# A whole decoder layer on one core: the stages' ends overlapped with the next stages' first steps

## The chip, the core and the metric

The kernel runs on one core of a Trainium2 chip. A core has five engines with an instruction stream each: TensorE (PE, matrix products and transposes), VectorE (DVE), ScalarE (ACT), GpSimd (POOL) and SyncE (SP, here a DMA queue). They meet only through semaphores. SBUF holds 128 partitions of on-chip memory; PSUM takes what Tensor writes. The metric is the time of one execution on the device in microseconds, as the median of several runs.

## What is computed

One decoder layer on x [64, 128, 128]: 64 sequences of 128 tokens with 128 features, each of its three parts behind a layer norm and added to x. Cut to what matters:

```python
def reference(x, ctx, mask, ...):
    x = x + latent_attention(layernorm(x))         # 16 heads, causal, rope, clip at 80
    x = x + cross_block(layernorm(x), ctx, mask)
    x = x + moe(layernorm(x))
    return x

def latent_attention(x):
    c_q, c_kv = x @ W_DQ, x @ W_DKV                          # 32 latents
    Q = concat(c_q @ W_UQ, rope(c_q @ W_QR))                 # 8 + 4 per head
    K = concat(c_kv @ W_UK, rope(x @ W_KR)); V = c_kv @ W_UV
    return softmax(causal(clip(Q K^T)) / sqrt(12)) V @ W_O

def cross_block(x, ctx, mask):                               # ctx [64, 120, 128]
    x = layer_norm(x + mha(x, x), g1, b1)                    # self attention, K serves as V
    x = layer_norm(x + mha(x, ctx, mask), g2, b2)            # cross attention
    return layer_norm(x + gelu(x @ ffW1 + ffb1) @ ffW2 + ffb2, g3, b3)

def moe(x):                                                  # 16 experts, the best 6
    gate = top6(softmax(x @ router_w.T + router_b)), normalised
    return sum_e gate[:, e] * (x @ expert_w[e])
```

## The kernel before

Activations stay in SBUF: X holds the residual, Y the input and output of the cross block, T the transposed tokens of the last stage. Each engine has its instructions written out by hand, in the same software pipeline, and each value is handed over by a named semaphore ("signal").

- **Latent attention**: 32 pairs of sequences (`NP`). In step g of `latent_attention` every engine works on six pairs at once: norm of g+3, projection of g+2, split of the projection and its transposes for g+1, scores and exponentials of g (`soft`), values of g-1, and output of g-2 (`outp`: transposes of O, the product with W_O, and Vector's sum into X, signal `took`). The functions are `pe_mla`, `act_mla`, `dve_mla`, `pool_mla`.
- **Self and cross attention**: again in pairs, 32 for self and 32 for cross in one pipeline of 64 (`pe_pair` and its like): norm g+3, projection g+2, scores g+1 (for the maximum that Vector takes), transposed scores and exponentials g, values g-1, transposes of the output g-2, output product and the norm behind it g-3 (on GpSimd: six operations, signal `done`). A step has four score slots, `slot(0)` to `slot(3)`. A step can be issued in two parts.
- **MLP**: 16 quads of sequences (`NQ`): `mlp_steps`. Step s does the transposes of quad s+1, the hidden and the output product of s, the norm behind it of s-1, and of s-3 the transposes of the normed tokens (into T) and the router's logits.
- **MoE**: 64 sequences. The gates of a tile of 4 sequences take 14 small Vector stages (`gate_stages`) and an exponential on ScalarE (`moe_exp`). Of the 16 expert products of a sequence ScalarE scales 8, which GpSimd adds in pairs, and Vector takes the other 8, one operation each (`moe_dve`, L1270).

What orders the work around the change is the order in the five blocks at the kernel's end (`@block.vector` and so on, from L1287): calls of the step functions for ranges of steps, and waits between the stages. The latent steps run from -3 to 33, and the first pair steps stand between the last of them. The MLP starts when all pairs are done, and the gates when the last logits are there. At the start Tensor raises 43 semaphores by 16 (`LEAD`; L1359), so that waits for "step minus something" are on positive numbers, and GpSimd does the same for 33. GpSimd clears V and writes its ones behind the first norm (L1449). Tensor transposes the mask and the router's weights (L1371) before the first xn.

## Time and profile before

| | |
|---|---|
| median of 3 runs | 1388.69 us (1387.67 to 1390.15) |
| profiled execution | 1381.39 us, its span 1379.3 us |
| busy, share of the span | Tensor 1226.4 us (89%), Vector 1183.0 (86%), ScalarE 980.8 (71%), GpSimd 805.0 (58%) |
| granted Tensor clock, mean | 0.977 |

The page cuts the span into 40 slices of about 34.5 us. Each digit is the busy share in tenths; the clock row is the granted Tensor clock in tenths of full speed:

```profile
PE   5888898877899899999999999995999969999998
DVE  5899999986899999998888888883687869999998
ACT  4788888874788888888888888884454436565564
PEclk9999999997999999999999999998999979999999
```

The slices with a lower clock digit are the 10th, the 28th and the 33rd, near 310, 950 and 1120 us: latent to self attention, cross attention to MLP, MLP to MoE. Times below are in us from the start of the span, and line numbers are those of the kernel before (in the changed kernel a line stands 1 to 4 further down in the step functions).

### The profile page before, as it was taken

The numbers are of one execution on the slowest core, as the hardware profiler recorded it, in microseconds if no ns is written. First come the engines' busy times: TensorE is split into PE (matmuls) and PEld (weight loads), VectorE is DVE, ScalarE is ACT, GpSimd is POOL, SyncE is SP. The second block draws the span as 40 slices with busy tenths as digits, with TensorE's granted clock in tenths as the row PEclk, the third lists the DMA queues.
The fourth block names the chain that finished last, engine by engine and source line by source line (L and its number), as shares of the span: only waits on it lengthen the run. The fifth ranks groups of instructions, "written<-read, shape, count | busy, mean of one in ns | idle before, by whom it ended". The sixth has DMA issues, their size and how long they took to land.

```text
span 1379.3 us, 51122 instructions
## 1 busy us (share of the span) xinstructions
PE 1226.4 (89%) x19272; PEld 819.7 (59%) x19272; DVE 1183.0 (86%) x2999; ACT 980.8 (71%) x1912; POOL 805.0 (58%) x1255
## 2 busy tenths in 40 slices
PE   5888898877899899999999999995999969999998
PEld 3666666655677777777777777774455543333333
DVE  5899999986899999998888888883687869999998
ACT  4788888874788888888888888884454436565564
POOL 6888888861266666654444344445233327676666
PEclk9999999997999999999999999998999979999999
DMA  8100000000000000000000000000000000000000
GB/s 180 59 3 2 3 3 3 3 2 2 3 4 3 2 3 3 3 6 14 17 16 15 17 14 17 14 7 2 1 1 0 0 1 14 18 18 18 18 17 24
DMA packets 26108, 18.92 MB, mean 14 GB/s; under 512 B 3905, under 2 KB 23345, under 8 KB 25905
## 3 DMA queue, kind: packets, MB, share of 16 engines
q1 hardware_dynamic: 25024, 15.83, 4.4%
q8 instruction: 153, 2.51, 0.8%
q14 instruction: 51, 0.41, 0.1%
q10 hardware_dynamic: 880, 0.17, 0.1%
HBM read 11.80 MB, written 4.19 MB: 12 GB/s over the span
## 4 chain that ended last, share of the span: by engine, by line
PE 36%; DVE 22%; issue 21%; POOL 12%; ACT 6%; POOLq 1%; DVEq 1%; DMA 0%; ACTq 0%
DVE V L1270 8%; PE B L232 5%; PE SS L982 4%; PE B L1004 4%; DVE negm L745 3%; PE PB L580 2%; PE PB L261 2%; PE PB L298 2%; PE B L561 2%; ACT QKT L733 2%; POOL r L888 2%; POOL rstdc L843 2%; DVE O L1249 2%; PE PB L301 2%; PE B L287 2%
## 5 line engine op out<-in xcount | busy, mean ns | idle before, releaser
L745 DVE TENSOR_REDUCE negm<-SS 128x8 bf16<-128x1024 f32 (+1 forms) x256 | 302.2, 1180 | 36.1 <-PE SS L518 34.2
L880 POOL TENSOR_TENSOR r<-r,mvc 128x256 f32<-128x256 f32 x64 | 39.3, 614 | 207.1 <-DVE mvc L830 207.1
L526 PE MATMUL SS<-mT,sel 32*128 32x128 bf16 (+1 forms) x2048 | 150.4, 223 | 0.9 <-ACT T L662 0.9
L530 PE MATMUL SS<-QKT 32*128 32x128 f16 (+1 forms) x2048 | 143.1, 215 | 0.0
L1236 POOL TENSOR_TENSOR P<-P 128x512 f32<-128x512 f32 x64 | 81.1, 1267 | 67.8 <-ACT P L1221 67.8
L518 PE MATMUL SS<-QKT 32*128 32x128 f16 (+1 forms) x2048 | 100.7, 215 | 17.9 <-DVE negm L745 8.8
L530 PEld LDWEIGHTS SS<-QKT 32*128 32x128 f16 (+1 forms) x2048 | 109.6, 111 | 0.0
L526 PEld LDWEIGHTS SS<-mT,sel 32*128 32x128 bf16 (+1 forms) x2048 | 106.0, 110 | 1.9 <-ACT T L662 1.6
L518 PEld LDWEIGHTS SS<-QKT 32*128 32x128 f16 x2048 | 72.2, 92 | 45.2 <-DVE negm L745 30.8
L1221 ACT ACTIVATE P<-B,gate 128x128 f32<-128x128 f32 x256 | 70.4, 413 | 34.9 <-PE B L1195 34.9
L369 DVE SCALAR_TENSOR_TENSOR P<-P,causal 128x1024 f32<-128x1024 f32 x64 | 86.1, 1366 | 0.0
L369 DVE SCALAR_TENSOR_TENSOR T<-T,causal 128x1024 f32<-128x1024 f32 x64 | 84.9, 1347 | 0.0
L662 ACT ACTIVATE T<-SS,maskbias 120x1024 f32<-120x1024 f32 x64 | 71.6, 1119 | 16.6 <-PE SS L530 14.0
L662 ACT ACTIVATE P<-SS,maskbias 120x1024 f32<-120x1024 f32 x64 | 71.6, 1118 | 15.1 <-PE SS L530 13.0
L1221 ACT ACTIVATE P<-SS,gate 128x128 f32<-128x128 f32 x256 | 69.4, 382 | 14.2 <-PE SS L1195 14.1
L665 ACT ACTIVATE P<-SS 128x1024 f32<-128x1024 f32 x64 | 65.9, 1029 | 12.7 <-PE SS L530 12.4
L665 ACT ACTIVATE T<-SS 128x1024 f32<-128x1024 f32 x64 | 65.9, 1029 | 10.9 <-PE SS L530 10.8
L1201 PE MATMUL PB<-w_e,P 128*128 128x512 f32 x128 | 61.6, 604 | 10.2 <-DVE V L1270 10.2
L549 PE MATMUL B<-T,V 128*32 128x128 f32 (+1 forms) x2048 | 69.6, 276 | 0.5 <-ACT OT L671 0.5
L549 PE MATMUL B<-P,V 128*32 128x128 f32 (+1 forms) x2048 | 69.6, 276 | 0.0
L733 ACT ACTIVATE QKT<-PB 128x1024 f16<-128x1024 f16 x64 | 65.1, 1017 | 0.6 <-PE PB L636 0.6
L947 POOL TENSOR_SCALAR ve<-mv 128x4 f32<-128x4 f32 x16 | 3.7, 230 | 104.2 <-DVE mv L1045 104.2
(218 smaller groups left out, 3902.5 us busy)
## 6 DMA issues: line engine op xcount, KB each, us to landing
out_dram<-O SPq DMA_DIRECT2D x64, 64.0 KB, 1.5
cx<-in_ctx SPq DMA_DIRECT2D x32, 120.0 KB, 2.2
mask_rows<-in_mask_Bx1xS2x_bk SPq DMA_DIRECT2D x1, 960.0 KB, 13.9
X<-in_x SPq DMA_DIRECT2D x2, 256.0 KB, 3.2
w_f<-in_L_xattn_ffW SPq DMA_DIRECT2D x2, 256.0 KB, 3.2
gb<-in_L_xattn_g SPq DMA_DIRECT2D x3, 64.0 KB, 4.3
gb<-in_L_xattn_b SPq DMA_DIRECT2D x3, 64.0 KB, 5.7
id<-in_c_ident SPq DMA_DIRECT2D x1, 64.0 KB, 2.0
```

Of the source, the lines that this page charges most:

```text
L369: v.scalar_tensor_tensor(z, z, P_LO, causal[:].unsqueeze(1).broadcast_to([128, 2 * NG, 128]), ALU.max, ALU.min).then_inc(m["clip"].sem, 1)
L518: mm = pe.matmul(SS[:, j % 2, h, 0:nk], QKT[r, 1 - p, b, 0, h, :], QKT[r, 1 - p, b, 1, h, 0:nk], start=not cross(1), stop=(not cross(1) or ...
L526: pe.matmul(SS[0:nkt, 2 + j % 2, h, :], sel[r, NG * bt + h, 0:nkt], mT[r, :], start=True, stop=False)
L530: mm = pe.matmul(SS[0:nkt, 2 + j % 2, h, :], QKT[r, p, bt, 1, h, 0:nkt], QKT[r, p, bt, 0, h, :], start=False, stop=True)
L549: mm = pe.matmul(B2[32 * c:32 * c + 32, b * 256 + g2 * 128:b * 256 + (g2 + 1) * 128], V[0:nk, (p4 + 3) % 4, 8 * b + 4 * g2 + c, 16 * i:16 ...
L662: act.activation(o, src, ACT.Exp, bias=maskbias[:, bass.ds(2 * (s - NP) + b, 1)], scale=SCALE_X).then_inc(pa["exp"].sem, 1)
L665: act.activation(o, src, ACT.Exp, scale=SCALE_X).then_inc(pa["exp"].sem, 1)
L733: act.activation(QKT[:, p, 1].rearrange("r t g k -> r (t g k)"), B0h.rearrange("r t g k -> r (t g k)"), ACT.Copy).then_inc(pa["qkB"].sem, 1)
L745: v.tensor_reduce(negm[:, 2 * u:2 * u + 2, NG * b:NG * b + NG], SS[:, 0:2, :, 0:nk], AX, ALU.max, negate=True).then_inc(pa["max"].sem, 1)
L1221: ins = act.activation(sc[:, m % 2, x, :], bank(m % 2, ex // 4)[:, ex % 4 * D:(ex % 4 + 1) * D], ACT.Copy, scale=gate[:, m // QW % 3, m % ...
L1236: po.tensor_tensor(padd[:, b2], sc[:, b2, 0:4], sc[:, b2, 4:8], ALU.add).then_inc(e["p1"].sem, 1)
L1270: v.scalar_tensor_tensor(total, src, gate[:, s % 3, b, x:x + 1], (X[:, n, :], psum3[:, b2])[x] if x < 2 else total, ALU.mult, ALU.add).the ...
```

## The change

The step functions stay, but for three things: the output part of a latent step can be issued in two parts (the transposes of OT and the reciprocal, then the rest), GpSimd's copy of a self attention's xn into Y moves into the second part of a pair step, and V is cleared in halves. The blocks at the end are ordered anew:

- start: SyncE raises the 43 semaphores of the pair stage, between the loads of X and those of the later weights. W_KR, the mask and the router's weights get a semaphore of their own, and so do the selector and the causal table, which are loaded behind the second part of X. The transposes of the mask and the router stand behind latent step -2. GpSimd clears the first half of V before the first norm and the second behind it.
- latent to self attention: pair step -3 (the norm of the first self attention rows) stands before latent step 30 rather than behind it. The last output (step 33) is cut: its first part, then the second half of pair step -1 and the first half of pair step 0, then its second part and the wait for the last sum, then the second half of pair step 0.
- cross attention to MLP: GpSimd copies the first quads, and MLP step -1 stands in the middle of pair step 63, MLP step 0 in the middle of pair step 65.
- MLP to MoE: six products of the first two sequences stand behind MLP step 16, gate tile 0 before step 16 and inside step 17, tile 1 behind step 17. ScalarE's exponential of tile 0 stands before step 16, and its first sequence behind step 17.

```diff
@@ sync
-            for dst, name in ((nsin[:], "c_nsin"), (psin[:], "c_psin"), (sel32[:], "c_sel"), (cosT[:], "c_cos"),
-                              (causal[:], "c_causal")):
+            for dst, name in ((nsin[:], "c_nsin"), (psin[:], "c_psin"), (cosT[:], "c_cos")):
...
+                if k == 2:
+                    sp.dma_start(sel32[:], a["c_sel"]).then_inc(s_late, 16)
+                    sp.dma_start(causal[:], a["c_causal"]).then_inc(s_late, 16)
...
-            for z in (*f.values(), *e.values()):
+            for z in (*pa.values(), *f.values(), *e.values()):
                 sp.sem_inc(z.sem, LEAD)
@@ tensor
-            for z in pa.values():
-                pe.sem_inc(z.sem, LEAD)
...
-            pe.wait_ge(s_w, 16 * 5)
+            pe.wait_ge(s_w, 16 * 4)
...
+            latent_attention(pe, pe_mla, -2, -1)
             pe.wait_ge(s_mask_f, 1)
...
-            latent_attention(pe, pe_mla, -2, NP - 1)
-
+            latent_attention(pe, pe_mla, -1, 0)
+            pe.wait_ge(s_init, 2)
+            latent_attention(pe, pe_mla, 0, NP - 2)
+
+            pe.wait_ge(mla["took"].sem, mla["took"].at(NP - 4))
+            pair_steps(pe, pe_pair, -3, -2)
+            latent_attention(pe, pe_mla, NP - 2, NP - 1)
...
-            pe.wait_ge(mla["took"].sem, mla["took"].at(NP - 3))
-            pair_steps(pe, pe_pair, -3, -2)
...
-            latent_attention(pe, pe_mla, NP + 1, NP + 2)
+            latent_attention(pe, pe_mla, NP + 1, NP + 2, 0)
+            pair_steps(pe, pe_pair, -1, 0, 1)
+            pair_steps(pe, pe_pair, 0, 1, 0)
+            latent_attention(pe, pe_mla, NP + 1, NP + 2, 1)
             pe.wait_ge(mla["took"].sem, mla["took"].at(NP))
-            pair_steps(pe, pe_pair, -1, 0, 1)
-            pair_steps(pe, pe_pair, 0, 2 * NP + 3)
-            pe.wait_ge(pa["done"].sem, pa["done"].at(2 * NP))
-            mlp_steps(pe, mlp_pe_step, -2, 4)
+            pair_steps(pe, pe_pair, 0, 1, 1)
+            pair_steps(pe, pe_pair, 1, 2 * NP - 1)
+
+            pair_steps(pe, pe_pair, 2 * NP - 1, 2 * NP, 0)
+            pe.wait_ge(pa["qkB"].sem, pa["qkB"].at(2 * NP))
+            mlp_steps(pe, mlp_pe_step, -1, 0)
+            pair_steps(pe, pe_pair, 2 * NP - 1, 2 * NP, 1)
+            pair_steps(pe, pe_pair, 2 * NP, 2 * NP + 1)
+            pair_steps(pe, pe_pair, 2 * NP + 1, 2 * NP + 2, 0)
+            pe.wait_ge(pa["exp"].sem, pa["exp"].at(8 * NP))
+            pe.wait_ge(pa["O"].sem, pa["O"].at(2 * NP))
+            mlp_steps(pe, mlp_pe_step, 0, 1)
+            pair_steps(pe, pe_pair, 2 * NP + 1, 2 * NP + 2, 1)
+            pair_steps(pe, pe_pair, 2 * NP + 2, 2 * NP + 3)
+            pe.wait_ge(pa["took"].sem, pa["took"].at(2 * NP))
+            mlp_steps(pe, mlp_pe_step, 1, 4)
             mlp_loop(pe, mlp_pe_step)
-            mlp_steps(pe, mlp_pe_step, 14, NQ + 3)
+            mlp_steps(pe, mlp_pe_step, 14, NQ + 1)
+
+            pe.wait_ge(f["h"].sem, f["h"].at(NHC * NQ))
+            pe.wait_ge(f["o"].sem, f["o"].at(NQ))
+            pe.wait_ge(f["r"].sem, f["r"].at(NQ))
+            moe_pe(pe, -1, 1)
+            mlp_steps(pe, mlp_pe_step, NQ + 1, NQ + 3)
             pe.wait_ge(f["l"].sem, f["l"].at(NQ))
-            moe_pe(pe, -1, B)
+            moe_pe(pe, 1, B)
@@ vector
...
+            v.wait_ge(f["l"].sem, f["l"].at(2))
+            gate_stages(v, 0, 0, 4)
+            mlp_steps(v, mlp_dve_step, NQ, NQ + 1)
+            mlp_dve_step(v, NQ + 1, (NQ + 1) % 2, lambda d: d < -1, lambda: gate_stages(v, 0, 4, NGATE))
+            gate_stages(v, 1, 0, NGATE)
+            mlp_steps(v, mlp_dve_step, NQ + 2, NQ + 3)
             v.wait_ge(f["l"].sem, f["l"].at(NQ))
-            gate_stages(v, 0, 0, NGATE)
-            gate_stages(v, 1, 0, NGATE)
             moe_dve(v)
@@ scalar
...
+            mlp_steps(act, mlp_act_step, 14, NQ)
+
             moe_exp(act, 0)
+            mlp_steps(act, mlp_act_step, NQ, NQ + 2)
+            moe_act(act, 0, 1)
+            mlp_steps(act, mlp_act_step, NQ + 2, NQ + 3)
             moe_exp(act, 1)
-            moe_act(act, 0, B)
+            moe_act(act, 1, B)
@@ gpsimd
-            latent_attention(po, pool_mla, -3, -2)
-            po.memset(V[:], 0.0).then_inc(s_vzero, 1)
...
+            for first in (0, 2):
+                vp = V[:, first:first + 2]
+                po.memset(vp, 0.0).then_inc(s_vzero, 1)
+                po.wait_ge(s_vzero, first // 2 + 1)
+                po.memset(vp[:, :, :, DH:DH + 1], 1.0)
+                po.memset(vp[:, :, :, 32 + DH:32 + DH + 1], 1.0).then_inc(s_vpad, 1)
+                latent_attention(po, pool_mla, first // 2 - 3, first // 2 - 2)
...
-            pair_steps(po, pool_pair, -3, 0)
+            pair_steps(po, pool_pair, -3, -2, 0)
+            latent_attention(po, pool_mla, NP - 2, NP - 1)
...
+            po.wait_ge(pa["done"].sem, pa["done"].at(NP + 6))
+            po.wait_ge(pa["PV"].sem, pa["PV"].at(2 * (2 * NP - 3)))
+            mlp_steps(po, mlp_pool_step, -2, -1)
+            pair_steps(po, pool_pair, 2 * NP - 1, 2 * NP)
...
```

At three places the order shows it. First Tensor from the end of latent step 29 on, before (L301 is a projection, L216 the scores, L232 the values and L287 the output product of the latent stage, L561 the transposes of the first self attention rows, L580 their projection):

```order
L301 MATMUL PB<-w_mla,XO 128x452
L216 MATMUL SS<-Y 128x128 x32
L242 MATMUL B<-id,OT 128x128 x4
L232 MATMUL B<-T,V 32x128 x16
L261 MATMUL PB<-id,Y 128x128 x16
L269 MATMUL B<-id,O 128x128 x2
L216 MATMUL SS<-Y 128x128 x32
L279 MATMUL PB<-id,Y 128x128 x8
L287 MATMUL B<-w_o,XO 128x128 x2
L232 MATMUL B<-T,V 32x128 x16
L561 MATMUL B<-id,xn 128x128 x2
L580 MATMUL PB<-w_x,XO 128x2x128 x2
```

and now, from the same place:

```order
L302 MATMUL PB<-w_mla,XO 128x452
L563 MATMUL B<-id,xn 128x128 x2
L217 MATMUL SS<-Y 128x128 x32
L243 MATMUL B<-id,OT 128x128 x4
L233 MATMUL B<-T,V 32x128 x16
L262 MATMUL PB<-id,Y 128x128 x16
L270 MATMUL B<-id,O 128x128 x2
L217 MATMUL SS<-Y 128x128 x32
L280 MATMUL PB<-id,Y 128x128 x8
L288 MATMUL B<-w_o,XO 128x128 x2
L233 MATMUL B<-T,V 32x128 x16
L582 MATMUL PB<-w_x,XO 128x2x128 x2
```

The transposes (L561, now L563) moved from between the step's last values and the projection to before the step. Second, Tensor at the end of the cross attention, before (L568 and L603 are transposes and L592 the product with the output weights of the pair stage, L549 the values, L969 to L1004 the MLP's transposes, hidden and output products):

```order
L568 MATMUL B<-id,OT 128x128 x4
L592 MATMUL B<-w_o,XO 128x128 x2
L603 MATMUL PB<-id,O 128x128 x2
L549 MATMUL B<-T,V 32x128 x32
L568 MATMUL B<-id,OT 128x128 x4
L592 MATMUL B<-w_o,XO 128x128 x2
L603 MATMUL PB<-id,O 128x128 x2
L592 MATMUL B<-w_o,XO 128x128 x2
L969 MATMUL PB<-id,V 128x128 x8
L982 MATMUL SS<-V,w_f 128x512 x4
L1004 MATMUL B<-P,w_f 128x512 x4
```

and now:

```order
L570 MATMUL B<-id,OT 128x128 x4
L594 MATMUL B<-w_o,XO 128x128 x2
L605 MATMUL PB<-id,O 128x128 x2
L551 MATMUL B<-T,V 32x128 x32
L570 MATMUL B<-id,OT 128x128 x4
L594 MATMUL B<-w_o,XO 128x128 x2
L973 MATMUL PB<-id,V 128x128 x4
L986 MATMUL SS<-V,w_f 128x512 x4
L1008 MATMUL B<-P,w_f 128x512 x4
L605 MATMUL PB<-id,O 128x128 x2
L594 MATMUL B<-w_o,XO 128x128 x2
```

The first quad's hidden and output products moved in front of the last pair's transposes and output product; four of the eight transposes (L969) moved further up, out of the piece. Third, Tensor at the end of the MLP, before (L975 are the output's transposes in MLP step 16, L988 and L997 the tokens' transposes and the logits, L1195 and L1201 the expert products):

```order
L975 MATMUL B<-id,V 128x128 x4
L988 MATMUL PB<-id,t 128x128 x4
L997 MATMUL PB<-w_r,QKT 128x16 x4
L988 MATMUL PB<-id,t 128x128 x4
L997 MATMUL PB<-w_r,QKT 128x16 x4
L988 MATMUL PB<-id,t 128x128 x4
L997 MATMUL PB<-w_r,QKT 128x16 x4
L1195 MATMUL SS<-w_e,P 128x512 x2
L1195 MATMUL B<-w_e,P 128x512 x2
L1201 MATMUL SS<-w_e,P 128x512 x2
```

and now:

```order
L979 MATMUL B<-id,V 128x128 x4
L992 MATMUL PB<-id,t 128x128 x4
L1001 MATMUL PB<-w_r,QKT 128x16 x4
L1199 MATMUL SS<-w_e,P 128x512 x2
L1199 MATMUL B<-w_e,P 128x512 x2
L1205 MATMUL SS<-w_e,P 128x512 x2
L992 MATMUL PB<-id,t 128x128 x4
L1001 MATMUL PB<-w_r,QKT 128x16 x4
L992 MATMUL PB<-id,t 128x128 x4
L1001 MATMUL PB<-w_r,QKT 128x16 x4
```

The first six expert products moved ahead of the last two tiles' transposes and logits.

## Rows read from the trace of the kernel before

**Rows 1.** Windows: stretch, length, busy time (instructions) by engine, granted clock, DMA

```profile
core 0: us, PE busy (x) PEld busy (x) DVE busy (x) ACT busy (x) POOL busy (x), PEclk, DMA share, GB/s
250.00:296.00 46.00, 41.11 (x844) 29.49 (x840) 42.49 (x77) 37.83 (x61) 37.71 (x53) 1.00 0.01 3
290.00:345.00 55.00, 39.86 (x656) 29.10 (x651) 38.70 (x63) 30.00 (x52) 17.54 (x29) 0.81 0.01 2
1105.00:1145.00 40.00, 30.01 (x95) 17.66 (x96) 27.48 (x140) 14.81 (x39) 12.39 (x18) 0.74 0.00 1
1160.00:1340.00 180.00, 171.48 (x384) 68.96 (x383) 180.00 (x730) 104.42 (x395) 123.21 (x156) 1.00 0.06 18
```

**Rows 2.** Chain of waits, start: start us, us, what

```profile
4.32 3.20 issue
```

**Rows 3.** Timeline, start: start, us, engine, line, operation, tiles [idle before <-releaser]

```profile
3.15 0.44 ACTq L1407 DMA_DIRECT2D w_ukv<-in_L_attn_W_UV  x1
...
5.09 0.61 POOL L461 TENSOR_TENSOR xn<-X,mv 128x256 f32<-128x256 f32 x1 [4.65 <-DVE mv L407]
...
7.41 2.66 POOL L1450 MEMSET V<- 128x3072 f32 x1
...
9.47 1.06 PE L1369 MATMUL PB<-w_ukv,w_dT 32*128 32x256 f32 x2
...
10.91 0.41 DVE L1312 COPY w_mla<-PB 128x256 f32<-128x256 f32 x1
...
12.17 1.88 PE L298 MATMUL PB<-w_mla,XO 128*128 128x452 f32 x2 [0.52 <-ACT XO L351]
```

**Rows 4.** DMA issues: KB each, us to landing

```profile
w_ukv<-in_L_attn_W_UV ACTq DMA_DIRECT2D x1, 16.0 KB, 2.6
```

**Rows 5.** Timeline, latent to self attention: GpSimd, Tensor, Vector

```profile
299.41 0.47 POOL L440 TENSOR_TENSOR Y<-Y 128x136 f32<-128x136 f32 x1 [5.35 <-DVE Y L382]
...
304.37 1.58 POOL L852 TENSOR_TENSOR xn<-X,mv 128x256 f32<-128x256 f32 x1 [1.10 <-issue]
...
309.05 0.66 PE L561 MATMUL B<-id,xn 128*128 128x128 f32 x2 [3.04 <-POOL xn L857]
310.52 2.05 PE L580 MATMUL PB<-w_x,XO 128*128 128x256 f32 x4 [0.81 <-ACT XO L678]
...
314.04 0.69 DVE L793 TENSOR_TENSOR QK<-PB,QK 128x512 f16<-128x512 f32 x1 [6.67 <-ACT V L694]
...
335.53 0.42 DVE L431 TENSOR_TENSOR X<-B,X 128x256 f32<-128x256 f32 x1 [1.78 <-PE B L287]
336.66 1.23 DVE L745 TENSOR_REDUCE negm<-SS 128x8 bf16<-128x1024 f32 x1 [0.71 <-PE SS L518]
...
342.38 1.23 DVE L745 TENSOR_REDUCE negm<-SS 128x8 bf16<-128x1024 f32 x1 [1.63 <-PE SS L518]
```

**Rows 6.** Timeline of Tensor, cross attention to MLP

```profile
949.66 0.44 PE L603 MATMUL PB<-id,O 128*128 128x128 f32 x2 [0.63 <-DVE O L757]
...
959.82 1.09 PE L969 MATMUL PB<-id,V 128*128 128x128 f32 x4 [8.54 <-POOL Y L892]
...
962.62 5.75 PE L982 MATMUL SS<-V,w_f 128*128 128x512 f32 x8
...
973.07 3.60 PE L982 MATMUL SS<-V,w_f 128*128 128x512 f32 x8
```

**Rows 7.** Timeline, MLP to MoE: Tensor, Vector, ScalarE

```profile
1117.08 1.87 PE L997 MATMUL PB<-w_r,QKT 128*128 128x16 f32 x8 [1.18 <-ACT T L1024]
...
1132.82 3.75 PE L1195 MATMUL SS<-w_e,P 128*128 128x512 f32 x4 [1.04 <-DVE L L1083]
...
1138.71 1.88 PE L1201 MATMUL SS<-w_e,P 128*128 128x512 f32 x4
...
1131.82 0.23 DVE L1083 TENSOR_TENSOR L<-PB,b_r 128x64 f32<-128x64 f32 x1 [4.14 <-PE PB L997]
...
1141.16 0.34 DVE L1270 SCALAR_TENSOR_TENSOR V<-SS,gate,X 128x128 f32<-128x128 f32 x1
...
1132.88 1.28 ACT L1207 ACT_TABLE_LOAD   x1 [3.04 <-DVE le L1134]
```

More of the change, by code:

```diff
@@ L238, in pe_mla @@
                 scores(0)
-            if outp is not None:
+            if outp is not None and part != 1:
                 pe.wait_ge(m["OT"].sem, m["OT"].at(2 * outp + 2))
@@ L281, in pe_mla @@
                 mm.then_inc(m["k2_ps"].sem, 1)
[L282 removed]
+            if outp is not None and part != 0:
                 pe.wait_ge(m["xo"].sem, m["xo"].at(g + 3))
@@ L390, in dve_mla @@
                 ins.then_inc(m["stats"].sem, 1)
-            if outp is not None:
+            if outp is not None and part != 1:
                 s = outp
@@ L427, in dve_mla @@
                 clip(soft, 1)
-            if outp is not None:
+            if outp is not None and part != 0:
                 s = outp
```

110 lines of the change are left out of this document (68 added, 42 removed).

## The prediction

> **What bounds the kernel now.** I read the page's busy shares and the 40 slices first. Vector is busy 86% and Tensor 89%, and the granted clock has a lower digit at three places: the ends of the latent stage, of the cross attention and of the MLP. The windows then compare a seam with the loops. In a latent stretch Vector is busy 42.49 of 46 us, in a mixture-of-experts (MoE) stretch 180.00 of 180, with the clock at 1.00. Around the latent end it is busy 38.70 of 55 us with the clock at 0.81, around the MLP end 27.48 of 40 with 0.74 [rows 1]. So the loops are limited by throughput and the seams by latency. The change leaves each loop's instructions and order as they are and touches only the seams, so each term below is a shift of the moment at which a loop gets its first work. At 92% busy the 55 us would hold 50.8 us of Vector work; with 38.70 there, at most about 12 us can be won at the first seam.
>
> **The start.** The chain waits from 4.32 us, when W_DKV has landed, to 7.52 for nothing but Tensor's own issue; what stands ahead of Tensor's first transpose are its 43 semaphore increments, which move to SyncE. From Tensor's start the chain is: transposes at 7.52, the product of the weights at 9.47 to 10.53, the last of its copies to w_mla at 10.91 to 11.32, and the first projection at 12.17 [rows 2, 3]. The last gap holds the mask's transposes and those of xn, though the first xn has been there since about 7.4, when GpSimd went on to clear V [rows 3]. After: Tensor starts at 4.4, its second product waits for W_UV (issued at 3.15, 2.6 us to landing) until about 5.8 and ends by 7.7 [rows 3, 4], w_mla is ready 0.8 later at 8.5, xn is transposed meanwhile, and the projection starts near 8.7: a gain of 3.4. Against it: half of V is now cleared ahead of the first xn. The clear of all took 2.66 us, so a half is 1.3, with two small clears 1.7. GpSimd's first xn operation started at 5.09 when its statistics came, after 4.65 us of idle and 33 increments of its own [rows 3]. If those took until 5, the half costs xn 1.7 us, of which 1.4 reach the projection; if they were done at 3, nothing. I take 0.5, **2.9 us for the start**, with ends 1.5 and 3.7. SyncE's 43 increments stand between the loads of X and the later weights, which nobody wants before the middle of the latent stage. The waits on w_r and maskbias (Tensor) and on the second half of V (ScalarE) end before the first scores; I price them at nothing, with 0.5 us as the worst.
>
> **The seam latent to self attention.** Three waits carry it. (a) Tensor ended step 30 at 306.01 and idled 3.04 us for xn, which GpSimd began at 304.37 next to Vector's causal products (1.58 us for an operation that takes 0.61 in [rows 3]), then waited for its copy, and ran the projection of 2.05 us to 312.5 [rows 5]. Now the first rows are normalised one step earlier. GpSimd idles there from 294.06 (5.35 us before 299.41), so its four operations, which took 304.37 to 308.7, are done by about 298.6, just when Tensor comes to the two transposes. They cost the step 0.4 us. The projection can start at 306.4 and take 1.1 on a warm clock. Vector's difference (L793), which came at 314.04 after 6.67 us of idle, comes at about 308.9: 5.1 us. (b) With no such gap the clock stays up and two short waits go: 0.7 more. (c) Vector idled 1.78 us before the last latent sum and 0.71 behind it [rows 5]. The round of that sum (transposing O, the copy, W_O, the sum: 2.9 us up to 336.66) is now passed by two score slots and the whole first half of pair step 0. That gives 2.9, and 0.8 of the 1.63 us of idle before the step's first maximum. But the round isn't gone: it now stands in the middle of pair step 0. ScalarE does its copy only behind the second exponential, and the third slot, so far released by that exponential, now waits for the sum. Copy 0.4, product 0.7, sum 0.4 and the passing on, 1.5 us, come behind it. So 5.1 + 0.7 + 2.9 + 0.8 - 1.5 = 8.0, **I take 7.9 us**. What is late next is GpSimd's xn for pair 3, which needs the last sum, 2.8 us later; the fourth slot covers it. Ends 5.5 and 9.5.
>
> **The seam cross attention to MLP.** Tensor waited 8.54 us, until 959.82, for the last of GpSimd's row norms, then 0.83 for its copy; the first hidden product ran at half clock, 5.75 us against 3.60 from the next step on [rows 6]. Now the transposes of quads 0 and 1 need only early pairs, and MLP step 0 stands behind the last use of SS and B2, which is the O ready at 949.6 (Vector released the transposes at 949.66). The quad-0 transposes in pair step 63 push ScalarE and with it the pair work by 0.5. Then: transposes 950.1 to 950.6, hidden product 3.5 on a warm clock to 954.1, with the table load and the GELUs behind it, output product, in as many pieces of the same size, 3.5 to 957.6. There the last pair's rows come: transposes, ScalarE's bias copy and its own copy, the product W_O and Vector's sum take 2.6, to 960.2. Two groups of transposes, and the hidden product of step 1 starts at about 961.3. It was 973.07 [rows 6]. **11.8 us**. GpSimd is the next to be late: its six operations for the last pair end near 965.3, and it has quad 1's square roots only after them, so Vector's end of step 1 slips to 970. Tensor needs that only two steps later. Ends 9.0 (the first product cold after all, and 0.7 of Vector's slip) and 12.8.
>
> **The seam MLP to MoE.** In step 16 Tensor's last product ends at 1118.95. From there to Vector's last logits at 1131.82 three engines pass two small tiles around; then two gate tiles, 9.3 us, until Vector's first expert row at 1141.16 [rows 7]. Now six expert products run from 1119.4, on a cold clock as before: 1132.82 to 1140.59, 7.6 us [rows 7]. Step 17's transposes begin at 1127.0 rather than 1122.1, and its logits reach Vector at 1129.7. Gate tile 0 by then lies in Vector's idle time (four stages before step 16, ten beside step 17). Tile 1 follows, held by ScalarE, which first scales row 0 (2.1 us) and copies step 18's tile; its exponential comes at 1132. Vector has tile 1 at 1134.3, the last logits at 1134.5, and starts row 0 there: 6.7 earlier. Row 1 needs products that Tensor starts only then. From a cold clock they come 1.7 us later than from a warm one, part of it behind row 0's 3.6 us. **6.4 us**, ends 4.5 and 7.5. From there Vector, full in [rows 1], sets the pace as before.
>
> A rule of the Trainium skill weighs here: "ScalarE: Activation LUTs" (What ACT_TABLE_LOAD costs) counts 1.28 us for the load and 1.38 us of drain, 2.66 us for every switch. In the row, the load before the gate's exponential takes 1.28 us, and nothing in it says that a drain comes on top [rows 7]. Both kernels load twice behind the start, but the changed one does this load ahead of the copies of step 16, on the way to the last logits. With the page's price this seam would give 1.4 us less and the sum 27.6.
>
> **Sum.** 2.9 + 7.9 + 11.8 + 6.4 = 29.0 us. The profiled execution took 1381.39 us (span 1379.3), so its like would be 1352.4. The timed runs have a median of 1388.69, 7.3 above it. I let that difference stand, which gives 1388.69 - 29.0 = **1359.7 us**.
>
> **Rivals.**
> A. The increments are not what holds Tensor at the start; it is something that every program pays. Then the product still ends at 10.5 and only the mask's transposes go: 0.4 instead of 2.9. For it: the rows name only "issue". Against: 33 increments fitted into GpSimd's first 5 us. Time 1362.2.
> B. The seams keep more latency than the chains show: the four low ends, 1.5 + 5.5 + 9.0 + 4.5 = 20.5, time 1368.2. For it: each chain has some ten hand-overs, and I priced all new collisions of GpSimd with Vector at nothing.
> C. It doesn't do what it says at the two attention seams: the last latent sum in pair step 0, and the MLP step between the last pair steps, delay what the overlap gains, and only the start and the MLP's end gain: 9.3, time 1379.4. Against: the wait of 8.54 us has nothing left that requires it.
> D. Slower. The place is Tensor in the latent loop and the self attention. If the first steps' order (mask transposes between projections, the extra waits) left the clock at its lower level for whole steps, a step would pay its Tensor work twice: 41.11 us busy in five steps' 46 us [rows 1] is 8.2 per step, so a slow step takes about 16.5 instead of 9.2, 7.3 more. It decides from 4 such steps on; eight cost 58, less 29.0 makes 1418. Against: all loops ran at 1.00, and in the seams the change removes idle time.
> E. Everything falls well (high ends 3.7 + 9.5 + 12.8 + 7.5 = 33.5): 1355.2.
>
> **Chances.** The forecast 0.55 (with E as its upper edge), A 0.12, B 0.22, C 0.07, D 0.02, and 0.02 for no change at all (a wait that I don't see gives all back). A measurement of this kernel tells about 0.2%, 2.8 us, from no change. Faster 0.96, same 0.02, slower 0.02. The range takes in E and B: 1354 to 1369.
>
> **What would show it.** First projection at 9.2 (not 12.2); no idle of over 1.5 us on Tensor between 300 and 335, and one of some 3 us in the middle of the first pair step; the MLP's second hidden product 11.8 us closer to the last cross exponential; the first expert row on Vector about 16 us behind Tensor's last product of MLP step 16 (it was 22.2, from 1118.95 to 1141.16); granted clock above 0.9 where 0.81 stood, still low at the MLP's end. The prediction is wrong if a loop's period changes, or if a seam's wait turns up again under another name with the same length.

## The result, and the profile after

The changed kernel takes 1345.5 us in the median of 4 runs (1344.5 to 1349.6), the one before 1389.3 in its 4 (1387.7 to 1390.2): ratio 0.969, 95% interval 0.967 to 0.971. That is 43.7 us, where 29.0 were forecast, and outside the range given on its fast side. The profiled execution took 1344.5 us against 1381.39, 36.9 less. The slices of the page of after (as in the front part: busy tenths, and the granted clock):

```profile
PE   6898988987899999999999999998899998999998
DVE  5999999987899999998888888886488788999998
PEclk9999999998999999999999999998999998999999
```

The windows that answer to [rows 1], over the same work (latent loop, latent end, MLP end, expert loop). Columns: stretch, length, busy time and count of each engine, granted clock, DMA:

```profile
250.00:296.00 46.00, 39.86 (x807) 28.98 (x807) 42.30 (x77) 37.64 (x60) 39.31 (x54) 1.00 0.01 3
287.00:342.00 55.00, 39.01 (x712) 29.17 (x710) 42.29 (x67) 32.86 (x55) 22.10 (x34) 0.91 0.01 2
1085.00:1125.00 40.00, 32.36 (x109) 17.66 (x108) 32.62 (x159) 17.66 (x45) 14.91 (x22) 0.83 0.00 1
1160.00:1310.00 150.00, 150.00 (x351) 66.38 (x350) 150.00 (x667) 96.59 (x361) 113.88 (x143) 1.00 0.07 20
```

The seams are fuller. But the last row is the news: Vector issues 667 instructions in 150 us where [rows 1] have 730 in 180, and Tensor, which idled there, is busy all the time. The expert loop itself runs faster, though not one of its instructions was changed.

Where the time went is read from landmarks that both traces have: how much earlier than in the trace of before the same instruction starts (us; the end by the spans). e1 to e15 are the experiments below. Each row is one profiled execution against one of before, and that one was quick: 1381.39 us, where 19 other runs of the same kernel took 1381.74 to 1395.71.

| | latent step 28 | copy of pair 1 | of pair 3 | of pair 61 | MLP loop | output of expert row 0 | end |
|---|---|---|---|---|---|---|---|
| after | 3.3 | 9.8 | 8.8 | 6.5 | 14.5 | 21.3 | 37.0 |
| after again (e11) | 0.8 | 6.7 | 2.4 | 1.1 | 11.6 | 17.4 | 33.1 |
| e1 start alone | 1.6 | 1.6 | -0.4 | -1.2 | -0.1 | -0.1 | 0.3 |
| e2 latent to self alone | -1.6 | 5.4 | 1.4 | 0.7 | 0.9 | 0.9 | 1.1 |
| e3 cross to MLP alone | -4.2 | -3.9 | -4.9 | -5.5 | 0.7 | 0.7 | 0.7 |
| e4 MLP to MoE alone | -1.5 | -1.2 | -2.2 | -2.2 | -1.9 | 4.0 | 19.7 |
| e8 quad 0 early | 2.5 | 8.4 | 4.2 | 2.4 | 13.0 | 18.8 | 34.7 |
| e10 statistics late | 1.3 | 4.4 | 3.4 | 1.6 | 10.6 | 16.4 | 32.2 |
| e12 both, and pinned | 2.3 | 5.7 | 2.5 | 1.3 | 13.4 | 20.1 | 22.1 |
| e15 early, in the middle | 2.6 | 11.0 | 8.0 | 6.8 | 18.9 | 26.0 | 42.1 |

From the output of row 0 to the end the changed kernel wins 15.7 us, and no term of the forecast stands for them. The terms themselves, 21.3 us in this execution, stayed below their 29.0. The medians lie 6.8 us further apart than the two profiled executions (43.7 against 36.9).

**Start.** After, Tensor, GpSimd (the rows that answer to [rows 3]; times here and below as start us, us, engine, line, operation, idle before):

```profile
4.19 0.37 PE L1381 MATMUL PB<-id,w_dqkv 128*32 128x128 f32 x1 [4.19 <-DMA w_dqkv<-in_L_attn_W_DKV]
5.90 0.97 PE L1385 MATMUL B<-w_uq,w_dT 32*128 32x192 f32 x2 [1.13 <-DMA w_ukv<-in_L_attn_W_UV]
9.16 1.88 PE L299 MATMUL PB<-w_mla,XO 128*128 128x452 f32 x2 [0.52 <-ACT XO L352]
3.32 1.38 POOL L1507 MEMSET V<- 128x1536 f32 x1 [2.88 <-issue]
5.28 0.65 POOL L462 TENSOR_TENSOR xn<-X,mv 128x256 f32<-128x256 f32 x1 [0.32 <-DVE mv L408]
```

Tensor starts when W_DKV lands, at 4.19 and not at 7.52: the 43 increments had held it for 3.3 us. GpSimd had been done with its own 33 at 3.3, so the half clear costs xn only 0.2 us. The projection comes 3.0 us earlier.

**Latent to self attention.** After, the rows that answer to [rows 5]:

```profile
289.06 1.43 POOL L451 TENSOR_TENSOR Y<-Y 128x128 f16<-128x128 f32 x1
289.01 1.22 DVE L370 SCALAR_TENSOR_TENSOR P<-P,causal 128x1024 f32<-128x1024 f32 x1
297.23 0.41 PE L563 MATMUL B<-id,xn 128*128 128x128 f32 x2 [0.51 <-issue]
304.86 0.48 PE L582 MATMUL PB<-w_x,XO 128*128 128x256 f32 x1
307.61 0.69 DVE L795 TENSOR_TENSOR QK<-PB,QK 128x512 f16<-128x512 f32 x1 [1.57 <-ACT V L696]
336.32 0.71 PE L288 MATMUL B<-w_o,XO 128*128 128x128 f32 x4 [1.50 <-ACT XO L352]
337.07 0.42 DVE L432 TENSOR_TENSOR X<-B,X 128x256 f32<-128x256 f32 x1 [0.71 <-PE B L288]
```

The waits of 3.04 and 6.67 us are gone, and the last sum stands in the middle of pair step 0, as forecast. What was lost is in the first two rows: Vector took the new rows' statistics ahead of its rope operations, GpSimd's difference (L451) came 0.05 us behind Vector's causal product and took 1.43 us instead of the 0.40 of the next step, and Tensor waited 1.24 us for it. Two of the forecast's signs didn't come: Tensor still idled once for over 1.5 us between 300 and 335 (2.19 us, until 328.49, for Vector's maximum), and its wait in the middle of pair step 0 is 1.50 us, not some 3.

**Cross attention to MLP.** Tensor after, answering to [rows 6]:

```profile
933.92 1.08 PE L973 MATMUL PB<-id,V 128*128 128x128 f32 x4 [0.67 <-issue]
935.36 1.94 PE L551 MATMUL B<-P,V 120*32 120x128 f32 x32
942.41 0.44 PE L605 MATMUL PB<-id,O 128*128 128x128 f32 x2 [0.63 <-DVE O L759]
948.19 3.60 PE L986 MATMUL SS<-V,w_f 128*128 128x512 f32 x8
958.53 1.88 PE L986 MATMUL SS<-V,w_f 128*128 128x512 f32 x4
```

The wait of 8.54 us is gone and the first hidden product is warm (3.60 us, not 5.75). But the values product at 935.36 took 1.94 us, where the one at 924.12 took 1.08, and L605 was only 2.0 us early by 942.41, having been 6.5 early in the loop. Two things lie in these 4.5 us. One is the granted clock, which was at 0.50 (1.2 of 2.4 GHz) from about 929.5 to 940.0, that is from before the MLP step in pair step 63 (933.92). The other is that this step waits for GpSimd's copy of quad 0. A second execution of the same kernel, e11, parts them: there the clock stayed at 1.00, and Tensor waited 1.56 us for the copy. After, then e11 (same columns as above), and e11's step:

```profile
930.00:935.00 5.00, 4.19 (x41) 3.61 (x39) 1.88 (x7) 2.23 (x2) 4.47 (x9) 0.50 0.01 3
930.00:935.00 5.00, 3.48 (x115) 2.76 (x105) 3.27 (x7) 3.83 (x7) 1.00 (x2) 1.00 0.01 3
939.37 0.63 PE L973 MATMUL PB<-id,V 128*128 128x128 f32 x4 [1.56 <-issue]
```

GpSimd's copy runs in e11 from 938.66 to 939.27. At the same L605 e11 has lost 2.1 us of its lead, not 4.5. So the wait didn't lower the clock, and why it fell in the one execution stays open.

**MLP to MoE.** After, answering to [rows 7]:

```profile
1103.72 3.66 PE L1199 MATMUL SS<-w_e,P 128*128 128x512 f32 x4
1119.75 3.78 PE L1199 MATMUL SS<-w_e,P 128*128 128x512 f32 x4 [1.88 <-DVE L L1087]
1119.73 0.35 DVE L1274 SCALAR_TENSOR_TENSOR V<-SS,gate,X 128x128 f32<-128x128 f32 x1
1100.23 1.28 ACT L1211 ACT_TABLE_LOAD   x1
1101.52 0.26 ACT L1211 ACTIVATE le<-le 128x64 f32<-128x64 f32 x1
```

Expert row 0 starts 21.4 us early. ScalarE's activation ahead of the table load ends at 1100.21 and the exponential follows it with nothing between, so 1.28 us is all the load took of ScalarE.

### The profile page after: what moved, and what is told of

Read it like the earlier page. It is cut to its first block, busy times and chain, and to the rows that moved or that the text cites. A ratio compares the mean times of both kernels' runs of the same rounds, so it can differ in the third digit from the quotient of the medians.

```text
span 1342.3 us, 51133 instructions
## 1 busy us (share of the span) xinstructions
PE 1214.7 (90%) x19272; PEld 821.7 (61%) x19272; DVE 1163.6 (87%) x2999; ACT 982.1 (73%) x1912; POOL 809.1 (60%) x1258
## 3 DMA queue, kind: packets, MB, share of 16 engines
HBM read 11.80 MB, written 4.19 MB: 12 GB/s over the span
## 4 chain that ended last, share of the span: by engine, by line
PE 41%; POOL 26%; issue 16%; DVE 10%; ACT 5%; POOLq 1%; DVEq 1%; DMA 0%; ACTq 0%; SPq 0%
PE SS L1199 4%; PE PB L1205 4%; PE B L1008 4%; PE B L1199 4%; PE SS L986 4%; PE SS L1205 4%; POOL rstd L467 3%; DVE negm L747 3%; POOL Y L457 3%; POOL veps L465 3%; PE PB L582 2%; ACT QKT L735 2%; POOL xn L470 2%; PE B L563 2%; POOL r L892 2%
## 5 line engine op out<-in xcount | busy, mean ns | idle before, releaser
L520 PE MATMUL SS<-QKT 32*128 32x128 f16 (+1 forms) x2048 | 100.7, 214 | 18.2 <-DVE negm L747 10.5
L1225 ACT ACTIVATE P<-B,gate 128x128 f32<-128x128 f32 x256 | 69.7, 385 | 34.7 <-PE B L1199 34.7
L664 ACT ACTIVATE T<-SS,maskbias 120x1024 f32<-120x1024 f32 x64 | 71.6, 1118 | 18.5 <-PE SS L532 16.4
L664 ACT ACTIVATE P<-SS,maskbias 120x1024 f32<-120x1024 f32 x64 | 71.6, 1118 | 15.7 <-PE SS L532 13.6
L1199 PE MATMUL SS<-w_e,P 128*128 128x512 f32 x128 | 63.8, 623 | 1.9 <-DVE L L1087 1.9
L780 DVE TENSOR_TENSOR r<-B,Y 128x256 f32<-128x256 f32 x64 | 27.1, 424 | 42.9 <-PE B L594 42.6
```

Source lines behind the costliest of these rows:

```text
L520: mm = pe.matmul(SS[:, j % 2, h, 0:nk], QKT[r, 1 - p, b, 0, h, :], QKT[r, 1 - p, b, 1, h, 0:nk], start=not cross(1), stop=(not cross(1) or ...
L664: act.activation(o, src, ACT.Exp, bias=maskbias[:, bass.ds(2 * (s - NP) + b, 1)], scale=SCALE_X).then_inc(pa["exp"].sem, 1)
L1199: pe.matmul(bank(m % 2, c), tb[:, m // QW % 2, m % QW, :], w_e[:, 4 * c:4 * c + 4, :].rearrange("p e n -> p (e n)"), start=True, stop=True ...
L1225: ins = act.activation(sc[:, m % 2, x, :], bank(m % 2, ex // 4)[:, ex % 4 * D:(ex % 4 + 1) * D], ACT.Copy, scale=gate[:, m // QW % 3, m % ...
```

## The experiments

### Which seam changed the expert loop: e1 to e4

Each is the kernel before with one seam of the change. All four also keep two small parts of it: the selector and the causal table are loaded behind the second part of X, with semaphores of their own, and GpSimd's copy of xn into Y stands in the second part of a pair step. Core of each edit:

```diff
e1 -            for z in pa.values():      (tensor; now on SyncE; V in halves)
e1 -                pe.sem_inc(z.sem, LEAD)
e2 +            latent_attention(pe, pe_mla, NP + 1, NP + 2, 0)   (and pair step -3 ahead)
e3 +            mlp_steps(pe, mlp_pe_step, -1, 0)   (inside pair step 63; step 0 inside 65)
e4 +            moe_pe(pe, -1, 1)   (behind MLP step 16; gates and exponential ahead)
```

> Only the start seam (increments on SyncE, V cleared in halves, base-to-Vector order) on the kernel before. By the steps of the forecast it gains 2.9 us, by the two profiles 3.0 us at the first projection. Theory P (the loop period of the expert stage changed because of the entry into it, that is by the seam MLP to MoE alone): gain 3 us, expert stage still 15.05 us per tile of four rows. Rival Q (any earlier shift of the phase flips the expert stage): period about 13.7 and a gain near 19 us.

> Only the seam latent attention to self attention on the kernel before. Forecast 7.9 us; the two profiles show 5.5 us at pair 1's copy, after losses of 1.3 and 0.9 us at latent steps 29 and 30. Theory P: gain 5.5 us, expert stage still 15.05 us per tile. Rival Q: period about 13.7 and some 21 us.

> Only the seam cross attention to MLP on the kernel before. Forecast 11.8 us; the two profiles show 8.0 us, after 4.5 us lost where TensorE's first MLP step waits for GpSimd's copy of quad 0. Theory P: gain 8 us, expert stage still 15.05 us per tile. Rival Q: period about 13.7 and some 24 us.

> Only the seam MLP to expert stage on the kernel before. Theory P: 6.9 us at the entry and some 16 us more in the loop, whose period falls from 15.05 to 13.7 us per tile of four rows: gain 22 to 23 us. Rival Q (the period was set by the earlier seams): 6.4 to 6.9 us only, period 15.05.

Measured, against 1388.84 us of before (19 runs, 1381.7 to 1395.7) on the same chip: e1 1384.4 (ratio 0.9985, 0.9964 to 1.0007), e2 1381.4 (0.9959, 0.9936 to 0.9982), e3 1376.5 (0.9932, 0.9905 to 0.9958), e4 1363.0 (0.9847, 0.9806 to 0.9888). By these ratios e1 gains 2.1 us (-1.0 to 5.0, not told from nothing), e2 5.7 (2.5 to 8.9), e3 9.4 (5.8 to 13.2) and e4 21.2 (15.6 to 26.9). The expert loop's period per tile, from the starts of Vector's rows, is 15.03 us in e1, e2, e3 and before (15.05 in the expectations, by rounded rows), and 13.73 in e4 and after. I call these the slow and the fast pattern. So theory P holds: the last seam alone changes the period. In e1 the first projection is 3.0 us early, as in after, but 1.4 of it is gone from the fifth latent step on, and e3, where Tensor still does its increments, is 4.2 us late there. The windows show the clock. e3, then before:

```profile
20.00:25.00 5.00, 4.65 (x32) 2.24 (x34) 0.40 (x3) 2.05 (x3) 1.24 (x2) 0.50 0.82 202
```

```profile
20.00:25.00 5.00, 4.11 (x49) 2.03 (x46) 1.31 (x8) 3.02 (x6) 1.99 (x4) 1.00 0.84 211
```

At half clock Tensor did 32 instructions for 49. The changed load order isn't needed for it: e6, e7, e9, e13, e16 and e17 have before's start word for word, show such dips between 19 and 39 us, and are 1.6 to 2.1 us late at latent step 28. Before's profiled execution is one in which the dip didn't come; its timed runs are up to 14 us above it.

### What a late Vector does: e5 and e14

```diff
+            for k in range(8):      (e14: range(2))
+                v.tensor_reduce(idle[:, k:k + 1], w_raw[:, 0:2, :]..., AX, ALU.add)
             moe_dve(v)
```

> The changed kernel with eight reductions on Vector ahead of its first expert row, a pure delay of some 4 to 5 us. Theory P (the expert loop has two steady patterns, and the one it falls into is set by how late Vector is against ScalarE, GpSimd and TensorE at the entry): the period goes back from 13.73 to 15.05 us per tile of four rows and the expert stage grows by the delay and some 16 us. Rival R (the order of the edited stages, not the phase, sets the period): period stays 13.73, only the delay is lost. Rival S (Vector catches up, since it has slack in the fast pattern): less than the delay is lost.

> The changed kernel with two reductions of 0.34 us on Vector ahead of its first expert row, a delay of 0.7 us where e5 had 2.7 us. Theory P with a narrow window: already flips to 15.05 us per tile. Theory P with a wide window: stays at 13.73 and at most 0.7 us is lost.

The eight took 2.7 us, not 4 to 5. e5: 1364.1 us (one run), period back at 15.03. e14: 1348.0 us, 13.73. So no instruction of the loop and no order need change for the pattern to change: 2.7 us on Vector flip it, 0.7 don't. The patterns themselves are steady from one execution to the next: after, e4, e8, e10, e11, e14 and e15 all have 13.73, and before, e1, e2, e3 and e6 all 15.03.

### What the difference is made of: e7

```diff
-                po.tensor_tensor(padd[:, b2], sc[:, b2, 0:4], sc[:, b2, 4:8], ALU.add)
+                po.tensor_tensor(padd[:, b2, 0:1], sc[:, b2, 0:1], sc[:, b2, 4:5], ALU.add)
...              (the second add cut to 128 columns too; the third has no more)
```

> The kernel before with GpSimd's three adds per expert row cut to 128 columns each (of the eight experts that ScalarE scales, only two are summed: the rest is left out). Vector's own work is the same. Theory P with its cause (Vector's small operations wait while GpSimd's long adds run): Vector's operations on the gate values fall from 0.8 to 1.06 us to the 0.15 to 0.3 us that they take alone, and the period falls to 13.7 us or less. Rival T (the pattern is one of waits between the engines, not of a shared port): the durations stay, period 15.05.

1363.7 us (one run), period 13.74. Groups of Vector and GpSimd in 120 us of the expert loop (count | busy us, mean ns | idle before), in before (1180 to 1300 us):

```profile
L1249 DVE SCALAR_TENSOR_TENSOR O<-V,epsT 128x128 f32<-128x128 f32 x32 | 16.1, 503 | 0.0
L1156 DVE SCALAR_TENSOR_TENSOR g<-g 128x4 f32<-128x4 f32 x9 | 9.5, 1060 | 0.0
L1176 DVE TENSOR_TENSOR gate<-graw,g 128x64 f32<-128x64 f32 x8 | 8.2, 1028 | 0.0
L1236 POOL TENSOR_TENSOR P<-P 128x512 f32<-128x512 f32 x33 | 41.8, 1267 | 33.3 <-ACT P L1221 33.3
```

in after (1160 to 1280), where the same operations are L1253, L1160 and L1180, and L1176 is an operation (L1172 in before) that pays here and not there:

```profile
L1253 DVE SCALAR_TENSOR_TENSOR O<-V,epsT 128x128 f32<-128x128 f32 x35 | 16.2, 462 | 0.0
L1176 DVE TENSOR_TENSOR g<-g 128x4 f32<-128x4 f32 x9 | 6.8, 757 | 0.0
L1180 DVE TENSOR_TENSOR gate<-graw,g 128x64 f32<-128x64 f32 x9 | 2.6, 285 | 0.0
L1160 DVE SCALAR_TENSOR_TENSOR g<-g 128x4 f32<-128x4 f32 x9 | 1.3, 148 | 0.0
```

and in e7 (1180 to 1300):

```profile
L1249 DVE SCALAR_TENSOR_TENSOR O<-V,epsT 128x128 f32<-128x128 f32 x35 | 14.0, 400 | 0.0
L1270 DVE SCALAR_TENSOR_TENSOR V<-SS,gate,X 128x128 f32<-128x128 f32 x18 | 6.3, 351 | 9.8 <-PE SS L1201 9.8
L1176 DVE TENSOR_TENSOR gate<-graw,g 128x64 f32<-128x64 f32 x9 | 1.9, 210 | 0.0
L1156 DVE SCALAR_TENSOR_TENSOR g<-g 128x4 f32<-128x4 f32 x9 | 1.3, 146 | 0.0
```

An operation on 4 columns takes 0.15 us alone and 1.06 in the slow pattern. The timeline shows what it waits for. In before:

```profile
1224.05 1.26 POOL L1236 TENSOR_TENSOR P<-P 128x512 f32<-128x512 f32 x1
1224.28 1.06 DVE L1156 SCALAR_TENSOR_TENSOR g<-g 128x4 f32<-128x4 f32 x1
```

Vector's operation starts 0.23 us into GpSimd's add and ends 0.03 behind it. Added up per tile over the eight operations that differ, Vector pays 1.30 us more before than after, the whole difference of the periods. The Trainium skill has the rule, in "SBUF — State Buffer", Who interferes with whom: a Vector instruction with two SBUF inputs contends with a GpSimd one that reads SBUF, and the contention is an exclusive lock. The trace agrees, in both directions: Vector's L1156 ends with GpSimd's add, and GpSimd's L451 above ended 0.26 us behind Vector's causal product. In e7 Vector waits for Tensor 15.4 of 120 us, 1.8 a tile, and the period is four Tensor rows of 3.43 us, 13.73: Tensor's own pace. So the same Vector work, with GpSimd's adds cut short, fills 11.9 us a tile (an estimate from these two numbers), and some 3.1 of the 15.03 in before are waiting inside instructions, 1.8 of the 13.73 in after. In before Vector with its collisions is slower than that, in after just not.

### Which engine picks the pattern: e6, e9, e13, e16, e17

All on the kernel before. e6 holds ScalarE, e9 and e13 GpSimd, e16 and e17 Tensor.

```diff
e6  +            act.wait_ge(e["gate"].sem, e["gate"].at(2))      (ahead of moe_act)
e9  +                po.wait_ge(e["gp"].sem, e["gp"].at((ND - 1) * (m - 1) + 1))   (every row m > 0)
e13 +                (the same, for m == 3 alone)
e16 +                    for k in range(6 if m == 3 else 0):
e16 +                        pe.matmul(bank(m % 2, 2), ...)          (ahead of row 3's own)
e17 +                    if m == 3: pe.wait_ge(e["acc"].sem, e["acc"].at(2))
```

> The kernel before with one wait more: ScalarE starts the expert rows only when Vector has the gates of tile 1 too, so that it runs no row ahead of Vector. This takes nothing away and can only delay. Theory P: the loop falls into the fast pattern, period near 13.7 us, and the kernel gets faster by 11 to 16 us in spite of the wait. Rival R (the order of the edited stages sets the period): period 15.05, 0 to 4 us slower.

> The kernel before with one wait more on GpSimd: it starts the first add of expert row m only when Vector has done its first operation of row m-1, so it is never two rows ahead. In the traces GpSimd starts the add of row r+1 about 0.3 us after Vector starts row r in the fast pattern, and 1.5 to 2.6 us before it in two rows of four in the slow one. Theory P (that lead is what tells the two patterns apart): the period falls from 15.05 to about 13.7 us per tile, and a wait alone makes the kernel 13 to 17 us faster. Rival U (the lead is only a symptom; Vector's rows are late for another reason): period 15.05 or more, 0 to 5 us slower.

> The kernel before with a single wait at a single row: GpSimd starts the first add of expert row 3 only when Vector has done its first operation of row 2. In e9 the same wait at every row gave 14.93 us per tile, since it also put every add 0.2 us later than in the fast pattern and Vector's two-input operations last until the add under way ends. Theory P (two self-keeping patterns, picked by the timing at the entry): one wait is enough, the period falls to 13.73 us for the rest of the stage, and the kernel gets 13 to 16 us faster. Rival V (the order of work at the entry is what differs, or the slow pattern is the one that all timings fall back to): back at 15.05 us within two tiles, 0 to 1 us gained.

> The kernel before with six more products of 0.43 us on TensorE once, ahead of those for ScalarE's half of expert row 3 (their result is overwritten). Pure added work, 2.6 us. Theory W (the pattern is picked by whether TensorE is behind or ahead of Vector at the entry): TensorE is behind from row 3 on, the period falls to 13.73 us per tile, and the kernel gets 10 to 14 us faster by added work. Rival X (the slow pattern is where the kernel before always ends, whoever is held): back at 15.05 us within two tiles, 0 to 2.6 us slower.

> The kernel before with one wait on TensorE: the products for ScalarE's half of expert row 3 start only when Vector has finished rows 0 and 1, so that those of Vector's half of row 2 behind them come some 1.7 us after Vector could take them. Theory W: 13.73 us per tile from row 3 on if this is enough to put TensorE behind. Rival X: 15.05 us.

| | median, us (before beside it) | ratio, interval | period |
|---|---|---|---|
| e6 | 1387.7 (1385.6) | 1.0021, 0.9998 to 1.0045 | 15.03 |
| e9 | 1384.4 (1389.2) | 0.998, 0.9957 to 1.0003 | 14.93 |
| e13 | 1386.7 (1387.2) | 0.9996, 0.9977 to 1.0015 | 15.03 |
| e16 | 1372.6 (1388.6) | 0.990, 0.9857 to 0.9942 | 13.73 |
| e17 | 1379.7 (one run; 1388.6) | none | 13.73 |

Three misses first. In e6 Vector needs GpSimd's sum for its second operation, so it waited with the others: row 1 found GpSimd exactly where before had it (0.62 us behind Vector's start in both). e13 was back in the slow pattern from the second tile on, as rival V said. e9 kept GpSimd one row behind for good and still won only 0.12 us a tile, so my lead of "two rows ahead" was a symptom. Its trace tells how the price is made. e9, then after, the same two operations:

```profile
1231.50 1.27 POOL L1238 TENSOR_TENSOR P<-P 128x512 f32<-128x512 f32 x1 [1.04 <-DVE V L1272]
1231.84 0.96 DVE L1172 TENSOR_TENSOR g<-g 128x4 f32<-128x4 f32 x1
```

```profile
1201.04 1.27 POOL L1240 TENSOR_TENSOR P<-P 128x512 f32<-128x512 f32 x1 [0.84 <-ACT P L1225]
1201.57 0.76 DVE L1176 TENSOR_TENSOR g<-g 128x4 f32<-128x4 f32 x1
```

Both end with the add (1232.80 and 1232.77; 1202.33 and 1202.31). The pin put each add 0.2 us later against Vector, and four such operations a tile pay it: 0.23 + 0.25 + 0.54 + 0.20 = 1.22 us on top of 13.73, and 14.93 was measured.

Then Tensor. Before's Tensor waits for Vector in the loop, e16's does not. Groups of Tensor in 120 us, before:

```profile
L1201 PE MATMUL PB<-w_e,P 128*128 128x512 f32 x64 | 30.9, 605 | 5.8 <-DVE V L1270 5.8
```

and e16, timeline of the added work, and the group:

```profile
1147.28 5.31 PE L1195 MATMUL B<-w_e,P 128*128 128x512 f32 x12
...
L1204 PE MATMUL PB<-w_e,P 128*128 128x512 f32 x69 | 32.5, 592 | 0.0
```

The six products are 12 instructions and held Tensor for 5.2 us (its next product starts at 1152.43), not 2.6. They put Tensor behind Vector once, and the loop stays in the fast pattern to its end: 5.2 us of useless work make the kernel 16.0 us faster by the medians, 10.2 by the profiled executions, and by the ratio 13.9 (8.1 to 19.9). e17 does it by a wait and pays more for it (row 2's start 9.5 us behind row 1's, not 4.7). So theory W: the pattern is picked by whether Tensor or Vector is behind at the entry. How a pattern keeps itself is read from the traces, not tested: with Tensor behind, its 3.43 us a row also space GpSimd's rows, which start 3.1 to 3.8 us apart; with Vector behind, ScalarE and GpSimd run ahead on what Tensor has finished, two of four rows start 2.6 us after the one before, their adds meet two more of Vector's operations (L1156 and L1176 above), and Vector stays behind. In the trace of the changed kernel row 1's products wait for the last logits (1119.75) and run on a cold clock (3.78 us), which puts Tensor behind: the very delay that the forecast priced as a loss of 1.7 us. e5 shows that this order is what counts there, since a later Vector alone undoes the gain.

### The two losses at the seams: e8, e10, e12, e15

```diff
e8  -            pair_steps(po, pool_pair, 2 * NP - 4, 2 * NP - 1)
e8  +            pair_steps(po, pool_pair, 2 * NP - 4, 2 * NP - 2)
e8               (waits and mlp_steps(po, mlp_pool_step, -2, -1) here)
e8  +            pair_steps(po, pool_pair, 2 * NP - 2, 2 * NP)
e10 -            latent_attention(v, dve_mla, NP // 2, NP - 3)
e10 +            latent_attention(v, dve_mla, NP // 2, NP - 2)
e15 +                if g == NP - 3: (waits) pair_steps(v, dve_pair, -3, -2)   (in dve_mla, behind t1)
```

e12 is e8, e10 and the wait of e9 together; e15 has e8's edit too.

> The changed kernel with GpSimd's copy of quad 0 moved ahead of its pair step 62, so that TensorE's first MLP step finds it done. Theory: TensorE does not wait at that step and the clock stays up behind it; of the 4.5 us lost there 3 to 4 come back, 1342 us. Rival: the wait was only the last to end, and something else of the drained pipeline holds TensorE as long: 0 to 1 us.

> The changed kernel with Vector's statistics of the first self attention rows back behind its latent step 29, where the kernel before had them. Theory (their place ahead of the rope operations is what holds up latent steps 29 and 30, 1.3 and 0.9 us): the 1.3 us come back, of 5.5 us net the seam gives about 6.8. Rival (the statistics are then late for GpSimd's normalization of those rows, and the loss only moves): 0, within 0.5 us.

> The changed kernel once more, beside the others on the same chip, as their reference. If the scatter of the kernel before (1381.7 to 1395.7 us) comes from stretches of lower granted clock in the first 60 us and at the seams, this one scatters too, by 3 to 6 us, with the expert stage at 13.73 us per tile in every one.

> The changed kernel with GpSimd's early copy of quad 0, Vector's late statistics, and the wait that pins GpSimd to one row ahead in the expert stage. Theory: 2.5 us from the copy, up to 1.3 us from the statistics, 0 from the wait since the changed kernel is in the fast pattern already: 3 to 4 us faster than the changed kernel. Rival: the copy's 2.5 us alone.

> The changed kernel with GpSimd's early copy of quad 0, and with Vector's statistics of the first self attention rows inside latent step 29, behind its rope operations. Theory: latent step 29 no longer loses its 0.6 us at the next rope operation, since GpSimd's rope work is not released later and does not run into Vector's long clip, and GpSimd still finds the statistics early: 0.6 to 2 us earlier at the first self attention copies than the changed kernel. Rival: the loss moves to step 30 as it did in e10: nothing gained.

Medians: e8 1341.9 us (1341.6 to 1346.8), e10 1349.4 (1347.6 to 1349.5), e11, the changed kernel again, 1345.0 (1343.7 to 1348.4), e12 1359.4 (1359.3 to 1359.6), e15 1343.6 (1339.4 to 1344.4; ratio to before 0.9682, 0.9666 to 0.9698).

The table of landmarks reads them. e10 takes the loss at latent step 29 away, but Tensor then waits 2.38 us for xn ahead of step 30 (0.51 in after), and the clock is low from 300 to 307.5: from step 28 to the copy of pair 1 e10 wins 3.1 us, the changed kernel 6.5 and 5.9. The loss moved, as the rival said, and grew, which the rival did not say: e10 is 4.4 us slower than e11 beside it by the medians. e15 wins 8.4 there and has the best place of the three: the loss at step 29 is gone, the 0.9 us at step 30 stay.

For the early copy of quad 0, from pair 61 to the MLP loop, the clock must be held apart. Executions with the clock at 1.00 there won 10.5 and 10.5 us without it (e11, e14) and 12.1 and 12.1 with it (e12, e15): the copy gives 1.6 us, where 3 to 4 were expected. With dips it was 6.1, 8.0 and 9.0 without (e3, after, e10) and 10.6 with it (e8). The theory's second half is wrong: e11's clock stayed up behind the wait, and e8's fell (936 to 939.5 us) with no wait there. e8's median met its 1342 us, but on a chip where before was faster too: its ratio, 0.9676, is that of e11, 0.9677.

e12 was expected 3 to 4 us faster than the changed kernel and is 14.5 slower than e11, another miss: the pin, priced at nothing, takes the fast pattern away (14.92 us a tile), and from row 0 to the end e12 wins 2.0 us where after wins 15.7. Of the versions run e15 has the shortest profiled execution (1339.4 us), but by the medians it is not told apart from the changed kernel.

## Why the prediction was wrong, point by point

- **"From there Vector, full in [rows 1], sets the pace as before": this step failed.** Vector was full in [rows 1], but with some 3.1 us a tile of waiting inside its own instructions, recorded as busy (e7), and the fast pattern has 1.3 less of it. The entry seam was priced as a shift of the start alone; it also put Tensor behind, and the loop fell into its fast pattern: 15.7 us by the profiled executions, shown by e4, undone by e5, and brought about on the kernel before by e16 and e17. Without them the time would be 1361.2 us, inside the range. The forecast did name a change of a loop's period as what would make it wrong, but gave it no chance.
- **Start, 2.9 us:** right, 3.0. Rival A is out: the increments did hold Tensor.
- **Latent to self attention, 7.9 us:** mis-sized by the profiles. 6.5 by the copy of pair 1, 5.5 by that of pair 3, and in e11, whose clock was at 0.52 from 330 to 355 us (0.88 in after), 5.9 and 1.6. The parts (a) and (c) came; the collision of L451 with the causal product, priced at nothing, took 1.3, and a wait for xn and its transposes at step 30 took 0.9, of which 0.4 were forecast. The timed runs of e2 (5.7, 2.5 to 8.9) don't tell 7.9 from 5.5.
- **Cross attention to MLP, 11.8 us:** 8.0 in this execution, 10.5 in e11. The MLP step in pair step 63 was to cost 0.5. With the clock at 1.00 it cost 2.1 (e11), since Tensor waited 1.56 us for GpSimd's copy: that term was mis-sized. The other 2.4 of the 4.5 came with the clock at half, which had fallen before that step.
- **MLP to MoE, 6.4 us:** 6.8 to the first output, 5.8 in e4 and e11; right. The six products, put at 7.6 us where [rows 7] give 7.8, took 7.1. The table load cost 1.28 us, not the 2.66 that the Trainium skill gives in "ScalarE: Activation LUTs" (What ACT_TABLE_LOAD costs).
- **The pair loops, unchanged:** 2.3 us of the gain were lost over their 60 steps, at most 0.6 in one; why is open.
- **The 7.3 us between before's profile and its median, let stand:** for the changed kernel the two are 1.0 apart, and in e11 the profiled execution is 3.4 above the median. That it would carry over was assumed, and 6.8 us of the miss are this. Its cause is open: dips of the clock in the first 60 us can't tell the two kernels apart, since the profiled executions of before and of after have none and those of all 17 experiments have one or more.

Added up: 29.0 forecast, 7.7 less at the seams, 15.7 more in the loop and 6.8 from the profile's distance to the median make the 43.7 measured (each rounded). Rival B was nearest for the seams (21.3 against 20.5 us), and the total was missed because no case held the loop.
